# First layer norm taken window by window, with the projection's barrier replaced by waits per window

**Profile.** How to read it: one execution, slowest core, us unless ns; L and a number is a source line. 1 busy time by engine, 2 the same in 40 slices (tenths; PEclk the granted TensorE clock), 3 DMA queues, 4 the chain that set the end, 5 groups by cost and what they waited for, 6 DMA issues and landing times.

```text
span 2187.2 us, 20963 instructions; the slowest of 8 cores (2181.6 to 2187.2 us)
## 1 busy us (share of the span) xinstructions
PE 1796.1 (82%) x8229; PEld 752.8 (34%) x8229; DVE 390.2 (18%) x653; ACT 349.2 (16%) x590; POOL 153.4 (7%) x294
## 2 busy tenths in 40 slices
PE   0609987399535999999999999699999999799980
PEld 0104442033101444444443333244444444333330
DVE  3170012311574111111100000311111111500005
ACT  3701210333342111111100000011110011100010
POOL 0000000000000000000001111000000000111110
PEclk9999999599756999999999999799999999999995
DMA  7003400134100444444433333144433333543332
GB/s 190 1 0 56 70 11 2 20 58 68 49 1 22 152 154 154 154 154 154 174 130 130 135 135 131 72 154 154 154 153 150 149 145 134 173 144 135 135 106 77
DMA packets 53428, 237.23 MB, mean 108 GB/s; under 512 B 7859, under 2 KB 8244, under 8 KB 36948
## 3 DMA queue, kind: packets, MB, share of 16 engines
q0 software_dynamic: 41648, 218.25, 29.7%
q1 hardware_dynamic: 11684, 17.64, 2.5%
HBM read 143.73 MB, written 8.39 MB: 70 GB/s over the span
## 4 chain that ended last, share of the span: by engine, by line
PE 71%; DMA 10%; DVE 10%; ACT 4%; issue 3%; DVEq 0%; SPq 0%; ACTq 0%; POOLq 0%
PE pb L219 71%; DMA WRDBT<-wd_t 4%; DMA WRDAT<-wd_t 4%; DVE SQTT L547 1%; DVE SQTT L888 1%; ACT SCRT L692 1%; DVE YPRE L698 1%; DVE XN1T L550 1%; ACT SQTT L466 1%; DVE SCRT L798 1%; DVE XT L801 1%; DVE PKF L443 1%; DVE SCRT L850 1%; DVE XT L853 1%; ACT SQTT L810 0%
## 5 line engine op out<-in xcount | busy, mean ns | idle before, releaser
L219 PE MATMUL pb<-X2NAT,WGUA 128*128 128x512 bf16 x2048 | 449.9, 382 | 18.4 <-DVE X2NAT L892 18.4
L219 PE MATMUL pb<-X2NBT,WGUB 128*128 128x512 bf16 x2048 | 449.7, 382 | 14.6 <-DVE X2NBT L892 14.1
L219 PEld LDWEIGHTS pb<-X2NAT,WGUA 128*128 128x128 bf16 x2048 | 200.6, 98 | 267.7 <-issue 29.8
L219 PEld LDWEIGHTS pb<-X2NBT,WGUB 128*128 128x128 bf16 x2048 | 200.7, 98 | 263.6 <-issue 25.6
L219 PE MATMUL pb<-FUSETB,WRDBT 128*128 128x512 bf16 x1024 | 232.3, 383 | 25.8 <-DMA WRDBT<-wd_t 24.9
L219 PE MATMUL pb<-FUSETA,WRDAT 128*128 128x512 bf16 x1024 | 227.3, 379 | 19.6 <-DMA WRDAT<-wd_t 17.8
L930 ACT ACTIVATE SCRT<-pb,SGC 128x512 f32<-128x512 f32 x128 | 88.0, 687 | 828.9 <-PE pb L219 828.9
L219 PE MATMUL pb<-SQTT,ONESB 128*1 128x512 bf16 (+1 forms) x224 | 92.9, 488 | 122.0 <-ACT SQTT L468 57.0
L219 PEld LDWEIGHTS pb<-FUSETB,WRDBT 128*128 128x128 bf16 x1024 | 97.2, 98 | 160.8 <-issue 55.7
L219 PE MATMUL pb<-XN1T,WRIT 128*128 128x512 bf16 (+1 forms) x768 | 120.3, 320 | 35.5 <-DVE XN1T L550 35.3
L219 PEld LDWEIGHTS pb<-FUSETA,WRDAT 128*128 128x128 bf16 x1024 | 96.8, 98 | 150.1 <-issue 41.6
(11 more groups left out here) (104 smaller groups left out, 759.4 us busy)
## 6 DMA issues: line engine op xcount, KB each, us to landing
WGUA<-wgu_t POOLq DMA_DIRECT2D x64, 1024.0 KB, 4.9
WGUB<-wgu_t POOLq DMA_DIRECT2D x64, 1024.0 KB, 4.9
WRDAT<-wd_t POOLq DMA_DIRECT2D x64, 512.0 KB, 3.4
WRDBT<-wd_t POOLq DMA_DIRECT2D x64, 512.0 KB, 3.4
WRIT<-w_in_t POOLq DMA_DIRECT2D x16, 512.0 KB, 5.9
XT<-xT SPq DMA_DIRECT2D x2, 4096.0 KB, 27.1
WROT<-w_out_t POOLq DMA_DIRECT2D x16, 512.0 KB, 6.1
out_xT<-XT SPq DMA_DIRECT2D x2, 4096.0 KB, 16.2
```

What stands on the lines that cost most here:

```text
L219: e.matmul(o, l, r, start=st, stop=sp))
```

**Starting point.**

- time, median of 3: 2189.07 us (2187.99 to 2189.81)
- the profiled execution: time, span: 2188.68 us, 2187.2 us (core 4, the slowest)
- spans of the 8 cores: 2181.6 to 2187.2 us
- mean granted clock of TensorE: 0.911 to 0.914 (cores 0 to 3), 0.932 to 0.934 (cores 4 to 7)

**Task.**

```python
def _layernorm(x, axis=-1, eps=1e-5):
    m = jnp.mean(x, axis=axis, keepdims=True)
    v = jnp.var(x, axis=axis, keepdims=True)
    return (x - m) / jnp.sqrt(v + eps)

def _L0_attn_ref(x, proj_in_w, proj_in_b, proj_out_w, proj_out_b, A, B_w, C_w, D_param):
    x_proj = x @ proj_in_w.T + proj_in_b              # x: (4, 2048, 2048)
    delta = jax.nn.softplus(x_proj @ B_w.T)
    # a scan over the positions with 16 states per channel gives ys
    y = ys @ proj_out_w.T + proj_out_b
    return y + x

x = x + _layernorm(_L0_attn_ref(_layernorm(x), ...))
x = x + _layernorm(_L0_ffn_ref(_layernorm(x), ...))   # 2048 -> 8192 (gate, up) -> 2048
```

**Patch.** The sums, the chain and the apply of a window are emitted together, one window after the other. ScalarE waits for the transfer of x of its own window alone. The apply of the first norm gets a scratch tile of its own, SQT4, where it used SQT(3), one of the four that ScalarE's copies and squares use. The barrier ahead of the projection goes; in its place TensorE waits, for the first output tile only, for the apply of each window before it uses it, and ScalarE waits once, before its first write to XPBT, for VectorE's last use of the region (PKF and S8R, which lie at the same addresses).

```diff
--- before.py
+++ after.py
@@ -143,6 +143,7 @@
     o_dcol = al.pin(186688, 64, 0, 5, "dcol")
     o_binc = al.pin(179456, 64, 0, 2, "binc")
     o_identf = al.pin(186176, 128 * 4, 0, 4, "identf")
+    o_sq4 = al.pin(208320, 512 * 2, 0, 12, "sqt4")
     import os as _os
     if _os.environ.get("KDEBUG_ALLOC"):
         for (o, s, a0, a1, n) in sorted(al.items):
@@ -276,6 +277,7 @@
     CH2 = SCRT[:, 512:1024]
     GS = SCRT[:, 0:512]
     SQTT = REG("SQTT", o_sq, 128, 2048, BF16)
+    SQT4 = REG("SQT4", o_sq4, 128, 512, BF16)
 
     def SQT(i):
         return SQTT[:, i * 512:(i + 1) * 512]
@@ -445,6 +447,7 @@
             vv2 = M("vector")
             W("scalar", t_vec, vv2)
     M("scalar")
+    v_pack_vec = t_vec.n
 
     ln_state = {"mb_busy": (t_vec, 0)}
 
@@ -456,7 +459,7 @@
             pe_j = {-2: t_pe.n, -1: t_pe.n}
             if wait_src is not None:
                 ws = wait_src if isinstance(wait_src, list) else [wait_src]
-                for pair in ws:
+                for pair in ([ws[wi]] if len(ws) == len(windows) else ws):
                     W("scalar", pair)
             for j in range(DT):
                 W("scalar", t_pe, pe_j[j - 2])
@@ -487,8 +490,10 @@
                 out=SRB1[0:1, c0:c1], in_=pb[7][0:1, 0:wl]))
             vv = M("vector")
             banks[6].r_trk = banks[7].r_trk = (t_vec, vv)
-        v_rows = t_vec.n
-        emit_ln_chain(windows, outs, apply_fn, v_rows, SRA1, SRB1)
+            emit_ln_chain([(c0, c1)], [outs[wi]],
+                          (None if apply_fn is None else
+                           lambda _w, a, b, v, wi=wi: apply_fn(wi, a, b, v)),
+                          vv, SRA1, SRB1)
 
     def emit_ln_chain(windows, outs, apply_fn, v_rows, ra=None, rb=None,
                       ba=6, bb=7):
@@ -540,28 +545,31 @@
             if apply_fn is not None:
                 apply_fn(wi, c0, c1, v_chain)
 
+    v_xn1_w = {}
+
     def ln1_apply(wi, c0, c1, v_chain):
         wl = c1 - c0
         W("vector", t_scl, v_chain)
         for j in range(DT):
             P("vector", lambda e, j=j, c0=c0, c1=c1, wl=wl: e.tensor_sub(
-                out=SQT(3)[:, 0:wl], in0=Xj(j, c0, c1), in1=MB1F[:, 0:wl]))
+                out=SQT4[:, 0:wl], in0=Xj(j, c0, c1), in1=MB1F[:, 0:wl]))
             CB("vector")
             P("vector", lambda e, j=j, c0=c0, c1=c1, wl=wl: e.tensor_mul(
-                out=XN1j(j, c0, c1), in0=SQT(3)[:, 0:wl], in1=INV1B[:, 0:wl]))
-            CB("vector")
-        ln_state["mb_busy"] = (t_vec, M("vector"))
+                out=XN1j(j, c0, c1), in0=SQT4[:, 0:wl], in1=INV1B[:, 0:wl]))
+            CB("vector")
+        v_xn1_w[wi] = M("vector")
+        ln_state["mb_busy"] = (t_vec, v_xn1_w[wi])
 
     emit_ln(WIN3, lambda j, c0, c1: Xj(j, c0, c1), True,
             [(MB1F, None, INV1B)] * 3, ln1_apply, v_xw)
     v_xn1_done = ln_state["mb_busy"][1]
     tap("xn1b", XN1T)
 
-    BAR()
-    W("tensor", t_vec, v_xn1_done)
     for t in range(DT):
         W("tensor", v_win[t])
         for wi, (w0, w1) in enumerate(WIN3):
+            if t == 0:
+                W("tensor", t_vec, v_xn1_w[wi])
             wl = w1 - w0
             bk = banks[(t * 3 + wi) % 4]
             pe_acquire(bk)
@@ -570,6 +578,8 @@
                    XN1j(j, w0, w1), j == 0, j == DT - 1, inc=(j == DT - 1))
             bk.w_pe = t_pe.n
             W("scalar", t_pe, bk.w_pe)
+            if t == 0 and wi == 0:
+                W("scalar", t_vec, v_pack_vec)
             P("scalar", lambda e, t=t, w0=w0, w1=w1, wl=wl, b=bk.idx:
               e.activation(out=XPBj(t, w0, w1), in_=pb[b][:, 0:wl],
                            func=AF.Identity, bias=BINC[:, t:t + 1]))
```

**Effect.** Run time went down by 1.4%.

The changed kernel takes 2157.77 us (median of 10 executions; 2189.78 us before), a ratio of 0.9855 with a 95% interval of 0.9836 to 0.9875: faster by 32 us, inside the range, 5 us above the forecast.

What follows compares the result with a forecast made beforehand. The prediction held that a serial order, no engine, bounds the kernel where the change acts. The projection starts 38 us earlier, less 1 to 2 us of wait: 2189.1 - 36.5 = 2152.6 us; predicted 2153, range 2146 to 2166 us.

Steps and rivals of the forecast that it cites:

- The start of the projection: First matmul after the windows' sums, chains and applies: predicted at about 128.5 us instead of 166.69, 38 us earlier.
- slow each other: ScalarE and VectorE reading x at the same time: if each slows the other by a tenth over 40 us, 4 us come back.
- the wait for window 2: TensorE in the projection's first output, after two windows of matmuls (10 to 13 us), waits for window 2's apply: 1 to 2 us.
- The rival: Stop and go before the 120 us projection brings half clock: some 110 us more, near 2260 us; slower given 0.03.
- the later sparse stretch: Stretch of the kernel before with mean granted clock 0.56, cited as the warning that the projection might fall to half clock.

Runs made afterwards that it cites:

- the changed kernel's repetition: The changed kernel run again unaltered on one chip, as yardstick for the other experiments, beside the kernel before (2191.5 us there): 2158.8 us, ratio 0.9839.

**Why the prediction was right, and where it was 5 us off.**

**The main cause of the outcome is the overlap**: ScalarE's copies and squares of windows 1 and 2, which were done before anything else could start, now run beneath VectorE's applies of windows 0 and 1. With the order of emission, the scratch tile and the waits per window kept and only this overlap taken away, the kernel took 2186.4 us, where the changed kernel took 2158.8 and the kernel before 2191.5 on the same chip: 27.6 of the 32.7 us go with it. With the barrier ahead of the projection put back and the overlap kept, it took 2169.0 us, so taking the barrier out is worth 10 us beside the overlap (7.8 us by the start and the length of the projection, from the traces). The two parts, 27.6 and 10.1 us, add to 5 us more than the whole: without the overlap all the rest of the change, the missing barrier included, gave only 5.1 us. By the end of the projection in the traces the parts are 27.0 and 7.8 of 33.2 us, so 3.4 of these 5 us come from behind the projection or from medians of few executions; no run separates the two. No run kept the shared scratch tile, so what the tile alone is worth is not shown.

**The start of the projection was predicted right.** The forecast went by the row before the change: a window's sums 20.2 us, 5.8 us from the last row copy to the apply, 21.2 us of apply. It gave a start near 128.5 us on core 4, 38 us earlier. Core 4 starts at 127.20 us, and the cores start at 127.92 us on average (165.63 before), 37.7 us earlier.

**ScalarE and VectorE do not slow each other.** The forecast held 4 us ready for that, and none was needed. These are the groups of core 4 in the changed kernel from 76 to 128 us, with the mean ns of one behind the comma:

```profile
L554 DVE TENSOR_TENSOR SQT<-XT,MB1F 128x512 bf16<-128x512 f32 x32 | 22.1, 692 | 6.2 <-ACT INV1B L542 3.1
...
L557 DVE TENSOR_TENSOR XN1T<-SQT,INV1B 128x512 bf16<-128x512 bf16 x32 | 13.6, 425 | 3.3
L471 ACT ACTIVATE SQTT<-XT 128x512 bf16<-128x512 f32 x16 | 10.0, 625 | 0.0
L469 ACT CAST SQTT<-XT 128x512 bf16<-128x512 f32 x16 | 9.7, 609 | 1.5 <-PE pb L220 1.5
```

Before the change, when they ran apart, the same four took 692, 425, 625 and 610 ns. The Trainium skill, in "SBUF — State Buffer", section "Who interferes with whom", says that only the port pair shared by VectorE and GpSimd causes contention. By that the overlap is free, and the trace agrees.

**The step that was mis-sized is the wait for window 2.** The forecast charged 1 to 2 us for TensorE's wait, in the first output tile, for the short last window's apply, and took the rest of the projection as unchanged. The projection took 125.5 us on average where it had taken 121.4: 4.1 us given back. The wait itself was 2.6 to 3.8 us (3.2 on average), since the 32 matmuls before it took 8.4 to 9.6 us, not the 10 to 13 of the forecast. That could be read before the change: there the first 32 matmuls of the projection took 8.4 to 9.5 us (8.9 on average), and 12.5 us of chain and apply less 8.9 is an estimate of 3.6. The rest, 0.9 us on average, has two sources: a second slow start behind the wait on cores 0, 3 and 7, and waits for the weights of a later output tile, 1.73, 0.85 and 1.10 us on cores 5, 6 and 7 (0.5 us on average over the 8). With the wait alone taken away (64 columns of an already finished window multiplied in its place), the projection took 121.4 us, on every core between 120.8 and 122.2, and the time fell by 4.6 us, though the executions were too few for the time to tell by itself. So the term was 4.1 us where the sum of the forecast (2189.1 - 36.5 = 2152.6 us, from a start 166.69 - 128.5 = 38.2 us earlier) holds 1.7. These 2.4 us, the 0.5 us by which the start came later, and the 0.7 us by which the kernel before measured higher in the longer series (2189.78 against 2189.07 us) are 3.6 of the 5.2 us between forecast and result. The last 1.6 us are not settled; the time is that of the slowest of 8 cores, and which core that is, and by how much, changes from one execution to the next.

The clock shows the second slow start. Right behind the wait, from 141 to 144 us, core 7 (2.64 us of wait, projection 127.29 us) and core 4 (3.41 us of wait, projection 124.66 us) of the changed kernel; columns as in the stretches above, PEclk being the third figure from the end:

```profile
141.00:144.00 3.00, 2.90 (x21) 1.57 (x22) 0.00 (x0) 0.31 (x1) 0.53 (x1) 0.50 0.00 0
```

```profile
141.00:144.00 3.00, 3.00 (x15) 1.36 (x14) 0.00 (x0) 0.38 (x1) 0.23 (x1) 1.00 0.55 85
```

Core 7 was granted 0.50, which is 1.2 GHz, where it had been granted 1.00 (2.4 GHz) before the wait, with 15 matmuls in the 3 us from 134 to 137. Core 4, with the longer wait, kept 1.00. Against their projections of before (121.49 and 121.36 us) core 7 lost 5.80 us, 3.2 more than its wait, and core 4 lost 3.30 us, no more than its wait. The timelines show what the slow pace cost: the matmuls behind the wait on core 2, which kept its pace, and on core 7 up to the end of the projection:

```profile
137.89 111.23 PE L220 MATMUL pb<-XN1T,WRIT 128*128 128x64 bf16 x736 [3.29 <-DVE XN1T L557]
```

```profile
141.10 31.64 PE L220 MATMUL pb<-XN1T,WRIT 128*128 128x64 bf16 x208 [2.64 <-DVE XN1T L557]
...
173.84 81.43 PE L220 MATMUL pb<-XN1T,WRIT 128*128 128x512 bf16 x528 [1.10 <-DMA WRIT<-w_in_t]
```

Core 2 took 111.23 us for its 736 matmuls, core 4 took 111.53, and core 7 took 114.17, of which 1.10 us were the wait for weights; so by estimate the slow pace cost core 7 some 1.8 us, and the weights 1.1. In the trace of the changed kernel's repetition no core waited more than 0.23 us for weights, and by the same reckoning the slow pace cost 1.3 to 3.6 us on six of the 8 cores. There it is nearly all of what follows the wait. Whether the change makes weights late is not shown. The Trainium skill, in "TensorE: Matmul & The Clock Gate", section "HAM oscillation — how this bites in real kernels", tells of a kernel in which a wait for DMA between bursts of matmuls drops the clock, so that the next burst starts slow. Cores 0, 3 and 7 here (0.57, 0.69 and 0.50 in this stretch) agree; the other five stayed at 1.00, though their waits (3.05 to 3.45 us) were longer than those of cores 0 and 7 (2.69 and 2.64 us).

**The rival did not come about.** The forecast named a projection at half clock as the way to end slower, at some 2260 us. From 180 to 250 us the granted clock was 1.00 on all 8 cores, with 437 to 464 matmuls recorded on each (451 to 465 before), and the later sparse stretch, which the forecast had taken its warning from, kept its 0.56 on core 4 (378 to 440 us before, 342 to 404 us after).

**What to carry to other kernels.**

Where two engines take turns over windows of the same data, look at what the second engine did while the first ran through all windows: emitting window by window is worth the shorter of the two. It costs one small buffer here, so that they don't share scratch; no run tried it with the scratch shared. When a barrier is replaced by waits per piece, work out when each piece is ready against when it is asked for, with the consumer at the pace that it really has; a short piece with a long fixed chain, last in the order, is what stalls. A stall in front of a dense stretch is priced with its own length and with the slower pace that may follow it.

**What the runs showed of the hardware.**

The 64-column apply takes 0.23 and 0.19 us for its two operations where the 512-column one takes 0.69 and 0.42, so window 2's chain and apply, an eighth of the columns, took 12.5 us before the change, where those of window 1, with 512 columns, took 26.4 (127.77 to 154.18 us on core 4). So the short window's chain and apply are longer than the 32 matmuls that run before window 2 is needed (8.9 us on average), and they set the wait.

In the profiled execution of the changed kernel cores 0 and 1 lost 19 us in the last stage: from about 1824 us to their end they took 347 us, the other six 327 to 328.5. Core 0 and core 2 from 1900 to 1950 us, PE's busy time, PEclk, DMA share and GB/s:

```profile
1900.00:1950.00 50.00, 49.63 (x185) 0.81 0.35 123
```

```profile
1900.00:1950.00 50.00, 46.88 (x212) 1.00 0.36 127
```

Two cores of a die ran at 0.81 of the full clock for at least 100 us, with 185 matmuls recorded where their neighbour had 212, while cores 2 and 3 of the same die stayed at 1.00. Why these two is open, and nothing was run on it.
